# Maxima products of two heads in 64 array rows each, from stacks of their own

**Profile.** One profiled execution on the slowest core, in us unless ns is written; L12 is line 12 of the kernel. 1 busy time (PEld: TensorE's weight loads), 2 busy tenths in 40 slices (PEclk: granted clock), 3 DMA queues, 4 the chain that ended last, 5 costly groups with the idle time before them and its releaser, 6 DMA issues. The chain is left out here.

```text
span 592.9 us, 10025 instructions
## 1 busy us (share of the span) xinstructions
PE 492.3 (83%) x3318; PEld 257.0 (43%) x3318; DVE 417.2 (70%) x1196; ACT 314.1 (53%) x624; POOL 147.0 (25%) x175
## 2 busy tenths in 40 slices
PE   3978899899960266856999999999999999999882
PEld 2546677644430122611233545445354454543331
DVE  7579945256640868998769888888878898884135
ACT  2434454465540374351366666766656667666673
POOL 3000005665773000011632012021020120211772
PEclk9989999999985576655679999999999999999996
DMA  4994199598335727940012003012030030000112
GB/s 125 249 136 50 39 283 282 146 275 210 34 32 128 173 108 217 312 141 12 31 46 80 28 14 100 10 41 78 13 91 25 13 101 9 19 10 9 28 40 76
DMA packets 100839, 56.56 MB, mean 95 GB/s; under 512 B 30314, under 2 KB 96132, under 8 KB 99588
## 3 DMA queue, kind: packets, MB, share of 16 engines
q1 hardware_dynamic: 95540, 50.67, 33.9%
q0 software_dynamic: 5248, 5.25, 5.2%
HBM read 40.58 MB, written 15.29 MB: 94 GB/s over the span
## 5 line engine op out<-in xcount | busy, mean ns | idle before, releaser
L1681 ACT ACTIVATE qk_mem<-pT 128x512 f32<-128x512 f32 (+3 forms) x320 | 146.5, 494 | 113.0 <-PE pT L885 109.9
L1377 DVE CUSTOM_DVE_ANT_0 pS<-pS,causal_row 128x640 f32<-128x640 f32 (+7 forms) x256 | 188.9, 780 | 19.0 <-PE pS L863 17.7
L863 PE MATMUL pS<-w1r 72*128 72x512 bf16 (+3 forms) x384 | 103.5, 362 | 7.5 <-DVE negm L1377 7.3
L885 PE MATMUL pT<-w1r 75*128 75x512 bf16 (+3 forms) x320 | 105.6, 344 | 4.7 <-ACT qk_mem L1681 1.8
L568 POOL TENSOR_SCALAR_AFFINE_SELECT qk_mem<-qk_mem 128x512 f32<-128x512 f32 x64 | 42.9, 670 | 217.5 <-ACT qk_mem L1681 192.4
L900 PE MATMUL pM<-qk_mem,xnT 128*32 128x512 f32 (+3 forms) x768 | 84.4, 511 | 7.2 <-DVE w2s L1453 4.1
L885 PEld LDWEIGHTS pT<-w1r 75*128 75x128 bf16 x320 | 33.1, 103 | 56.0 <-ACT qk_mem L1681 36.9
L863 PEld LDWEIGHTS pS<-w1r 72*128 72x128 bf16 x384 | 36.6, 106 | 38.0 <-DVE negm L1377 21.1
L517 POOL DMA_INDIRECT mem<-xn_rows,g_idx x24 | 23.3, 970 | 99.0 <-DVE s_idx L1228 86.2
L530 POOL DMA_INDIRECT acc_rows<-mem,s_idx x24 | 37.2, 1548 | 18.5 <-DVE mem L1267 9.5
L1377 DVE DVE_READ_ACCUMULATOR2_ANT negm<- 128x1 f32 x256 | 36.0, 141 | 0.0
(11 more groups left out here) (281 smaller groups left out, 744.4 us busy)
## 6 DMA issues: line engine op xcount, KB each, us to landing
w1r<-in_L_ffn_W_dram SPq DMA_DIRECT2D x24, 512.0 KB, 5.8
w1r<-q_scr SPq DMA_DIRECT2D x24, 192.0 KB
w1r<-k_scr SPq DMA_DIRECT2D x24, 192.0 KB
acc_rows<-mem SPq DMA_DIRECT2D x4, 1024.0 KB, 9.4
w1r<-acc_rows SPq DMA_DIRECT2D x16, 256.0 KB, 5.1
w2s<-in_L_ffn_W_dram SPq DMA_DIRECT2D x4, 768.0 KB, 13.0
mem<-in_L_ffn_w_dram SPq DMA_DIRECT2D x1, 2048.0 KB, 11.9
mem<-in_L_ffn_w_dram SPq DMA_DIRECT2D x8, 256.0 KB, 6.5
```

Of the source, the lines that this page charges most:

```text
L863: last = nc.tensor.matmul(pS[:, u % 2, at:at + w], stack(0, g)[0:KQ, h, qt * P:qt * P + P], stack(1, g)[0:KQ, h, k0:k0 + w], start=True, s ...
L885: nc.tensor.matmul(bank, stack(1, g)[0:KM, j, kt * P:kt * P + P], stack(0, g)[0:KM, j, q0:q0 + cols], start=True, stop=True).then_inc(sm[" ...
L1377: last = nc.vector.tensor_tensor_reduce(row, row, causal_row[:, S - keys:S], 1.0, -3.0e38, ALU.add, ALU.max, negm[:, j + h, qt:qt + 1])
L1681: nc.scalar.activation(pr1[:, n % 2, j, 0:cols], pT[:, j % 2, 0:cols], ACT.Exp, scale=SC1).then_inc(sm["s_e1"], 1)
```

**Starting point.**

- median of 3 runs: 588.66 us
- profiled execution, its time: 594.74 us
- its span: 592.9 us
- PE busy: 492.3 us (83%)
- DVE busy: 417.2 us (70%)
- ACT busy: 314.1 us (53%)
- POOL busy: 147.0 us (25%)
- granted TensorE clock, mean: 0.897

**Task.**

```python
    def _L1_attn_ref(x, Wq, bq, Wkd, bkd, Wku, bku, Wo, bo):
        q = (x @ Wq + bq).reshape(B, T, H, D)
        kv_latent = jax.nn.gelu(x @ Wkd + bkd, approximate=False)
        lat = kv_latent[..., :L] + kv_latent[..., L:]
        kv = lat @ Wku + bku
        k = kv[..., :C].reshape(B, T, H, D)
        v = kv[..., C:].reshape(B, T, H, D)
        attn = jnp.einsum('bqhd,bkhd->bhqk', q, k) * scale
        attn = jnp.where(causal, attn, -jnp.inf)
        attn = jax.nn.softmax(attn, axis=-1)
        out = jnp.einsum('bhqk,bkhd->bqhd', attn, v).reshape(B, T, C)
        return out @ Wo + bo
```

**Modification.** The maxima products no longer read the 72-row stack but a second pair of stacks of their own. Each holds eight products of parts (the ninth, lowest with lowest, is left out of the maxima) interleaved for 8 dimensions, 64 rows for each of two pairs of heads: heads 0 and 1 of a group in rows 0 to 63, heads 2 and 3 in rows 64 to 127. The units come in twos whose products alternate between the two halves of the array rows. Wide units (over 512 keys) of a two are issued together once both halves of pS are free; a narrow unit holds a head of either half. The own stacks are filled by sixteen transfers of sixteen rows each, in a ring of two; the second pass's stacks now take 13 transfers in place of 7, in a ring of two. In a step both first scores go ahead of the units, and the weighing of the step before follows the units in place of ending the step. VectorE normalises ahead of the step's units.

```diff
     UNITS = []
-    for u in range(8):
-        UNITS += [(u // 2, 1, 4 + 2 * (u % 2)), (u // 2, 1, 5 + 2 * (u % 2)), (2 * (u // 4), 2, u % 4)]
+    WIDE = [(jj, qt) for jj in range(2) for qt in range(4, 8)]
+    NARROW = [(jj, qt) for jj in range(2) for qt in range(4)]
+    for i in range(4):
+        (ja, qa), (jb, qb) = WIDE[2 * i:2 * i + 2]
+        UNITS += [(ja, 1, qa), (2 + ja, 1, qa)]
+        UNITS += [(jj, 2, qt) for jj, qt in NARROW[2 * i:2 * i + 2]]
+        UNITS += [(jb, 1, qb), (2 + jb, 1, qb)]
...
-        return min(NG * NU, NU + 5 + 3 * n, AHEAD + 2 * n)
+        return min(NG * NU, NU + 4 + 4 * n, AHEAD + 2 * n)
...
+            def load_pair(g):
+                b, g4 = g // (NG // B), g % (NG // B)
+
+                sp.wait_ge(sm["s_scr"], 16 * 6 * (b + 1))
+                if g < 2:
+
+                    sp.wait_ge(sm["s_x1"], 4)
+                else:
+
+                    sp.wait_ge(sm["s_um"], NU * (g - 1))
+                for r in range(8):
+                    x, y = r // 3, r % 3
+                    for side in range(2):
+                        part = (q_scr[b, x, g4], k_scr[b, y, g4])[side]
+                        sp.dma_start(pair(side, g)[r:r + 121:8, :],
+                                     part.rearrange("h d n -> (h d) n")).then_inc(s_pair[g % 2], 16)
...
             store_parts(0)
+            load_pair(0)
             load_stack(0)
             load_experts()
             store_parts(1)
+            load_pair(1)
             load_stack(1)
-            load_stack(2)
             store_m(0)
+            load_pair(2)
...
-                if n % NSTEP == 0 and n // NSTEP + 2 < NG and n:
-                    load_stack(n // NSTEP + 2)
+                if n % NSTEP == 0 and n // NSTEP + 1 < NG and n:
+                    load_stack(n // NSTEP + 1)
+                if n % NSTEP == 9 and (n + 27) // NSTEP < NG:
+                    load_pair((n + 27) // NSTEP)
...
+            def product(u, j, at, k0, w):
+
+                g, qt = u // NU, UNITS[u % NU][2]
+                rows, o = slice(64 * (j // 2), 64 * (j // 2) + 64), (j % 2) * S
+                return nc.tensor.matmul(pS[:, u % 2, at:at + w], pair(0, g)[rows, o + qt * P:o + qt * P + P],
+                                        pair(1, g)[rows, o + k0:o + k0 + w], start=True, stop=True)
...
             def unit(u):
...
+                pair_free(u)
                 if u >= 2:
                     pe.wait_ge(sm["s_um"], u - 1)
+                j, heads, qt = UNITS[u % NU]
                 keys = (qt + 1) * P
                 if heads == 2:
-                    spans = [(j, 0, 0, keys), (j + 1, 512, 0, keys)]
+                    product(u, j, 0, 0, keys)
+                    product(u, 2 + j, 512, 0, keys).then_inc(sm["s_u"], 1)
                 else:
-                    spans = [(j, 0, 0, 512), (j, 512, 512, keys - 512)]
...
+            def two_units(u):
+
+                j, heads, qt = UNITS[u % NU]
+                if heads == 2:
+                    unit(u)
+                    unit(u + 1)
+                else:
+                    pair_free(u)
+                    pe.wait_ge(sm["s_um"], u)
+                    keys = (qt + 1) * P
+                    product(u, j, 0, 0, 512)
+                    product(u + 1, j + 2, 0, 0, 512)
+                    product(u, j, 512, 512, keys - 512).then_inc(sm["s_u"], 1)
+                    product(u + 1, j + 2, 512, 512, keys - 512).then_inc(sm["s_u"], 1)
...
                 if not last_step:
                     score(n, 0)
-                for u in units[:1]:
-                    unit(u)
-                if not last_step:
                     score(n, 1)
                 if n >= 2 and ends(n - 2) >= 0:
                     turn_acc(ends(n - 2))
-                for u in units[1:]:
-                    unit(u)
+                for u in units[::2]:
+                    two_units(u)
+                if 1 <= n < SPREAD0:
+                    weigh(n - 1)
...
-                if 1 <= n <= NG * NSTEP:
+                if SPREAD0 <= n <= NG * NSTEP:
                     weigh(n - 1)
```

More of the change, by code:

```diff
@@ L84, in build @@
         acc_rows = nc.dram_tensor("acc_rows", [NACC * T, D], fp32, kind="Internal").ap()
-        q_scr = nc.dram_tensor("q_scr", [B, 3, NG // B, DH, GH * S], bf16, kind="Internal").ap()
-        k_scr = nc.dram_tensor("k_scr", [B, 3, NG // B, DH, GH * S], bf16, kind="Internal").ap()
+        q_scr = nc.dram_tensor("q_scr", [B, 3, NG // B, 2, DH, 2 * S], bf16, kind="Internal").ap()
+        k_scr = nc.dram_tensor("k_scr", [B, 3, NG // B, 2, DH, 2 * S], bf16, kind="Internal").ap()
         m_scr = nc.dram_tensor("m_scr", [NG, 3 * GH * BT, P], bf16, kind="Internal").ap()
@@ L185, in build, with pair @@
         SM = GH * S
+        PM = 2 * S
+        def pair(side, g):
+            o = (2 * (g % 2) + side) * PM
+            return stack_mem[:, o:o + PM]
         def stack(side, g):
-            o = (2 * (g % 3) + side) * SM
+            o = 4 * PM + (2 * (g % 2) + side) * SM
             return stack_mem[:, o:o + SM].rearrange("p (j t) -> p j t", j=GH)
@@ L259, in build @@
         s_sc = [sem(f"s_sc{i}") for i in range(2)]
-        s_stk = [sem(f"s_stk{i}") for i in range(3)]
+        s_stk = [sem(f"s_stk{i}") for i in range(2)]
+        s_pair = [sem(f"s_pair{i}") for i in range(2)]
         s_ysd = [sem(f"s_ysd{i}") for i in range(2)]
@@ L318, in stack_ready, with pair_ready @@
         def stack_ready(eng, g):
-            eng.wait_ge(s_stk[g % 3], 16 * 7 * (g // 3 + 1))
+            eng.wait_ge(s_stk[g % 2], 16 * 13 * (g // 2 + 1))
+        def pair_ready(eng, g):
+            eng.wait_ge(s_pair[g % 2], 16 * 16 * (g // 2 + 1))
         DONE = [("s_fin2", 2), ("s_finp", 2), ("s_fin2", 4), ("s_fin2", 6)]
@@ L414, in load_stack @@
                 sp.wait_ge(sm["s_scr"], 16 * 6 * (b + 1))
-                if g < 2:
-                    sp.wait_ge(sm["s_x1"], 4 * g + 4)
-                if g == 2:
+                if g == 0:
+                    sp.wait_ge(sm["s_x1"], 8)
+                if g == 1:
                     sp.wait_ge(sm["s_vv"], NC)
-                if g >= 3:
-                    sp.wait_ge(sm["s_s1"], GH * NSTEP * (g - 2))
+                if g >= 2:
+                    sp.wait_ge(sm["s_s1"], GH * NSTEP * (g - 1))
                 for x in range(3):
@@ L427, in load_stack @@
                     for side in range(2):
[L429 to L433, removed]
+                        for h in range(2):
+                            part = (q_scr[b, x, g4, h].unsqueeze(1).to_broadcast([DH, 3, 2 * S]),
+                                    k_scr[b, :, g4, h].rearrange("y d n -> d y n"))[side]
+                            sp.dma_start(stack(side, g)[rows, 2 * h:2 * h + 2, :].rearrange("p j t -> p (j t)"),
+                                         part).then_inc(s_stk[g % 2], 16)
+                sp.dma_start(stack(1, g)[KQ:KM, :, :].rearrange("p j t -> p (j t)"), ones_rows).then_inc(s_stk[g % 2], 16)
+            def load_pair(g):
[11 more added lines that the diff above has]
+                                     part.rearrange("h d n -> (h d) n")).then_inc(s_pair[g % 2], 16)
             def store_parts(b):
@@ L438, in store_parts @@
                         sp.wait_ge(sm[name], nth_split(b, side, 2 * b + 1))
-                        sp.dma_start((q_scr, k_scr)[side][b, st].rearrange("g d (j t) -> (g d j) t", j=GH),
+                        sp.dma_start((q_scr, k_scr)[side][b, st].rearrange("g h d (j t) -> (g h d j) t", j=2),
                                      parts[side][:, st, b * S:b * S + S]).then_inc(sm["s_scr"], 16)
@@ L845, in count_earlier @@
                 nc.tensor.matmul(pT[:, 0, NT * E1:2 * NT * E1], onesb[:, :], oh, start=True, stop=True).then_inc(sm["s_rk"], 1)
-            def unit(u):
-                g = u // NU
-                j, heads, qt = UNITS[u % NU]
+            def product(u, j, at, k0, w):
[3 more added lines that the diff above has]
+                                        pair(1, g)[rows, o + k0:o + k0 + w], start=True, stop=True)
@@ L850, in unit, with pair_free @@
+            def pair_free(u):
                 if u % NU == 0:
-                    stack_ready(pe, g)
+                    pair_ready(pe, u // NU)
                 if u == 0:
                     pe.wait_ge(sm["s_rest"], 4)
+            def unit(u):
+                pair_free(u)
                 if u >= 2:
                     pe.wait_ge(sm["s_um"], u - 1)
+                j, heads, qt = UNITS[u % NU]
                 keys = (qt + 1) * P
                 if heads == 2:
-                    spans = [(j, 0, 0, keys), (j + 1, 512, 0, keys)]
-                else:
-                    spans = [(j, 0, 0, 512), (j, 512, 512, keys - 512)]
@@ L876, in score @@
                 if n % NSTEP == 0 and j == 0:
+                    stack_ready(pe, g)
                     pe.wait_ge(sm["s_mrow"], 16 * (g + 1))
@@ L1173, in regroup @@
```

(13 more changed lines are left out.)

**Effect.** Run time went up by 2.6%.

The changed kernel takes 605.05 us (median of 4 runs, 601.96 to 607.30) against 587.95 us for the kernel before in the same comparison: ratio 1.026, 95% interval 1.021 to 1.031, so 2.6% slower. A ratio leaves out executions that took over 1.5% more than the fastest of their kernel.

The account below looks back on a forecast made before the run. TensorE was taken to set the pace in the long stage (busy 38.62 of 40 us), VectorE ahead of it; 588.7 less 18 for 6.5 groups plus 7 ahead of the long stage gave 578 us, range 564 to 592 us.

Parts of the forecast that it names:

- the new place of the weighing: In the step of the second pass: the weighing, put earlier, should neither cost nor save much.
- the first unit: Ahead of the long stage: sixteen issues in place of seven delay the first unit by about 2 us.
- The issue of an added transfer: Transfers filling the stacks: each of sixteen issues estimated at 0.4 us, in place of seven at 0.64 us.
- The gain of the pairing: Long stage: maxima products stream together, some 25 us of streaming goes; 18 us off the time for 6.5 groups.
- a step of three us: Long stage: a head group is 12 steps of three us each, 36 us of time.
- The wait for both halves of pS: Long stage: VectorE idles an estimated 0.6 us in 8 of 12 steps; its other work fills a part.
- the strongest way to a slower time: VectorE's gap stays unfilled, each group takes 37 us, 10 us lost ahead: 602 us; slower by over 1% had 0.15.
- The loss of 5 us on the units ahead of the long stage: Ahead of the long stage, VectorE nearly always busy: ten wide pairs without overlap add about 5 us.
- the end keeps its time: Last 16 steps: they have no units and keep their time.

**Why the prediction was wrong.**

578 us were forecast, a gain of 11, and the kernel took 605.05 us, a loss of 17.

The main cause is the new place of the weighing (the exponentials times v) in the step of the second pass, which the prediction called neither a cost nor a gain. Put back to the end of the step, with everything else as changed, the kernel took 590.5 us in place of 605.05, ratio 0.998 (0.994 to 1.002) to the kernel before. ScalarE's exponentials and TensorE's scores take turns on the two banks of pT, which hold one score each. The changed step has the maxima products of the units and the weighing in one block between the second and the third score. In step 7, with four 512-column scores, the block was 1.5 us long, ScalarE stood idle for 1.26 us and the step took 3.4 us; with the weighing at the end ScalarE waited 0.64 us there and the step took 2.9 us. The prediction looked at what each engine does and not at the order of a step: which engine each stretch of TensorE's work keeps waiting.

With the weighing put back in the first twelve steps alone the kernel took 596.8 us, so over half of the cost (8.2 of 14.6 us) lies there. In those steps TensorE is at 0.50 of its clock for a time, and weighing four heads by 512 columns takes 1.93 us in place of 1.06. In the changed kernel the clock was half until past 310 us, and in the three kernels that differ from it by the weighing alone or by the weighing and the load below, until before 300. Steps 2 to 5 took 15.9 us in the changed kernel and 9.6 us with the weighing at the end. That the order of the step kept the clock down is likely and not shown: the kernel before, with the weighing at the end, also had half clock until past 300 us in its trace, and took 15.8 us for these steps. So part of what the edit gives back is a gain that the kernel before did not have there. In the later groups the early weighing costs 0.86 us a group, as some steps get longer and others shorter.

The second cause is the load of row maxima that opens step 0, the first of the 96 steps. The prediction did see that the added transfers cost time, and put it at the first unit, about 2 us. There it cost nothing: the first unit starts at 234.1 us in both kernels. The queue of SyncE took its price elsewhere. The row maxima of the first group were ready at 272.9 us, their store was issued at 279.0 us behind the transfers of two stacks, and TensorE waited 8.7 us for the rows. With the store put ahead of one of the stacks the kernel took 597.3 us in place of 605.05, ratio 1.008, and step 0 began 7.2 us earlier. The step that failed is the choice of the transfer to look at: the sum priced the first consumer of the longer queue, and not the most urgent one behind it. The issue of an added transfer, put at 0.4 us without a row, took 0.59 us.

The gain of the pairing was foreseen rightly in kind, and mis-sized. The maxima products of all widths fell from 80.9 to 46.3 us of busy time in the stretches of 230 us, 35 us where some 25 were forecast. But 18 us of the kernel's time in 6.5 groups were forecast, 2.8 us a group, from a group of 36 us; the twelve steps of a group in fact took 39.1 us before, and no row stood behind a step of three us. The group fell to 38.5 us in the changed kernel and to 37.7 us with the weighing at the end. With all products in the same half of the rows, in the kernel that also has the weighing at the end and the rows' store first, it took 39.4 us, so pairing alone gives 1.7 us a group, some 11 us in 6.5 groups. With both edits and the pairing TensorE is busy 38.50 of 40 us and VectorE 34.86. TensorE's work still counts there, as the run without side by side streaming shows; no run tells what else holds the group at 37.7 us. The Trainium skill, "TensorEngine Tiling (Array Packing)", section "PSUM Bottleneck", says: "Tiling speeds up TensorE but not PSUM evacuation". The trace agrees: VectorE's maxima over 1024 keys, read from PSUM, took 1,228 ns each before and 1,247 ns after.

The wait for both halves of pS, the two places for maxima products, was priced at 0.6 us in 8 of 12 steps and named as the strongest way to a slower time. It costs nothing. With wide units issued one by one the kernel took 605.6 us and a group 38.53 us, the same as with the wait. TensorE waited only 1.2 us for VectorE ahead of 144 of these products, so in most steps VectorE is done with both units before TensorE comes to the next pair. That slower way was said to end at 602 us; its own terms (588.7, one us in each of 6.5 groups, 10 us ahead) add up to 605 us, and that this is the measured time is chance, as the mechanism was another. The loss of 5 us on the units ahead of the long stage did not come either: the row maxima of group 0 were complete 1.1 us later than before.

That the end keeps its time held: from the last unit to the end of the span 51.6 us before and 51.2 after.

With the row maxima's store first and the weighing at the end, the kernel took 582.3 us, ratio 0.984 (0.977 to 0.991). The pairing itself is thus a gain, and what came with it turned it into a loss. That 582.3 us lies near the forecast of 578 doesn't bear the forecast out: the pairing gave less than was put down for it, and the cost ahead of the long stage did not come where it was expected.

**What to carry to other kernels.**

Where two engines take turns on a small ring, here ScalarE and TensorE on two banks, look at what stands between two turns: work in one block, here 1.5 us, is covered only as far as the other engine has work in the ring. Moving it can make a new block elsewhere, as the weighing did with the experts' products, so the whole period has to be timed and not one step. A longer queue of transfers is paid by the most urgent transfer behind it, so after adding any, look at what is issued last and waited for first. And the first steps after a quiet stretch deserve a look of their own: over half of the cost of the early weighing lay in eleven of 80 steps, where TensorE was at half clock for a time.

**What the runs showed of the hardware that was not expected.**

Four products of 512 columns, two in each half of the array rows, take 0.61 us when issued as two of one half and then two of the other, and 0.60 us when issued in turns. Two start together and two about 0.22 us later in both orders, by the profile. The Trainium skill, "TensorE: Matmul & The Clock Gate", section "The mechanism", says that matmuls start and end in program order. By that the first order should take one slot more; the measured 0.61 us doesn't show it.

A fully busy TensorE did not have its full clock in one execution: with all products in one half of the rows it was busy 35.00 of 35 us from 315 to 350 us at a granted 0.53, and the clock was 1.00 afterwards. No run here explains it.

Each of the added transfers, sixteen rows of 4 KB, held SyncE's queue for 0.59 us, against an estimate of 0.4 us, and the 24-row ones of 8 KB before held it for 0.64 to 0.76 us: a third of the bytes in a transfer saved little of its issue.
